# Expert outputs: one plain write per row and a sum at the end, in place of accumulating writes

**Profiler page.** The page is one execution under the profiler, slowest core; times in us unless marked ns, Lnnn a source line. Parts: engine busy times, 40 slices in busy tenths (PEclk is TensorE's granted clock), DMA queues, the critical chain, the costliest instruction groups (busy, mean ns, idle before and its releaser), DMA issues.

```text
span 1568.3 us, 30482 instructions
## 1 busy us (share of the span) xinstructions
PE 1394.7 (89%) x10492; PEld 1205.0 (77%) x10492; DVE 775.4 (49%) x1923; ACT 644.2 (41%) x1314; POOL 835.7 (53%) x1049
## 2 busy tenths in 40 slices
PE   5899999985999999999999999936999999999990
PEld 4788888873788887888888887735988888888880
DVE  4777777752256666466666665651222222222230
ACT  1455555552233332333333332213655555555550
POOL 3444444432343544444454443445888888888872
PEclk9999999996999999999999999977999999999995
DMA  9622222304200001011100000052455455455457
GB/s 327 228 94 94 90 94 93 108 14 143 109 15 21 21 22 22 21 21 21 21 21 21 20 14 15 14 118 67 82 84 85 83 83 84 85 82 84 85 79 120
DMA packets 85054, 113.92 MB, mean 73 GB/s; under 512 B 14737, under 2 KB 66578, under 8 KB 84690
## 3 DMA queue, kind: packets, MB, share of 16 engines
q0 software_dynamic: 36000, 42.36, 16.5%
q1 hardware_dynamic: 44338, 65.98, 13.3%
q10 hardware_dynamic: 4608, 4.20, 0.8%
HBM read 75.80 MB, written 40.90 MB: 74 GB/s over the span
## 4 chain that ended last, share of the span: by engine, by line
PE 55%; DMA 27%; issue 5%; ACT 4%; SPq 3%; POOL 2%; DVE 2%; ACTq 0%; POOLq 0%; DVEq 0%
PE ps L1472 18%; PE ps L1479 17%; DMA odd_out<-work,slot_rows 13%; DMA out<-work,slot_rows 12%; PE ps L1360 5%; PE ps L1379 3%; ACT expert_d L842 2%; PE ps L1389 2%; PE ps L1425 2%; PE ps L1521 2%; PE ps L1465 1%; DMA recs_dram<-recs 1%; PE ps L1402 1%; POOL recs_dram L770 1%; SPq L526 1%
## 5 line engine op out<-in xcount | busy, mean ns | idle before, releaser
L1601 PE MATMUL ps<-work,fc_w 128*128 128x128 f32 x2304 | 282.5, 276 | 1.0 <-ACT fc_w L957 1.0
L1601 PEld LDWEIGHTS ps<-work,fc_w 128*128 128x128 f32 x2304 | 270.3, 193 | 1.4 <-issue 1.3
L1327 DVE TENSOR_TENSOR work<-work,ps 128x256 f32<-128x256 f32 x144 | 60.7, 422 | 324.2 <-ACT work L965 324.2
L957 ACT ACTIVATE fc_w<-expert_gu 128x1024 f32 x144 | 152.2, 1057 | 48.9 <-issue 48.9
L800 POOL DMA_INDIRECT work<-xm_dram,slot_rows x144 | 141.7, 984 | 51.7 <-issue 39.0
L703 POOL TENSOR_TENSOR b_var<-b_mv,eps_col 128x2 f32<-128x2 f32 x48 | 9.9, 206 | 298.9 <-DVE b_mv L1098 225.8
L770 POOL DMA_INDIRECT recs_dram<-recs x128 | 131.1, 1024 | 54.5 <-issue 46.6
L1618 PE MATMUL ps<-expert_d,work 128*128 x576 | 148.3, 380 | 0.1
L947 ACT ACTIVATE work<-ps 128x256 f32<-128x256 f32 x144 | 55.1, 383 | 176.1 <-PE ps L1609 176.1
L810 POOL DMA_INDIRECT odd_out<-work,slot_rows x72 | 114.3, 1587 | 24.1 <-issue 22.9
L810 POOL DMA_INDIRECT out<-work,slot_rows x72 | 114.3, 1588 | 24.0 <-issue 21.7
(11 more groups left out here) (200 smaller groups left out, 2588.1 us busy)
## 6 DMA issues: line engine op xcount, KB each, us to landing
expert_gu<-in_x SPq DMA_DIRECT2D x32, 384.0 KB, 3.1
expert_gu<-in_xT SPq DMA_DIRECT2D x32, 384.0 KB, 3.6
expert_gu<-in_expert_gu SPq DMA_DIRECT2D x1, 8192.0 KB, 24.8
odd_out<-zeros SPq DMA_DIRECT2D x1, 4224.0 KB, 21.1
h_dram<-work ACTq DMA_DIRECT2D x32, 128.0 KB, 1.7
work<-h_dram SPq DMA_DIRECT2D x32, 128.0 KB, 2.8
xm_dram<-work SPq DMA_DIRECT2D x32, 128.0 KB
out<-work SPq DMA_DIRECT2D x32, 128.0 KB, 2.4
```

Source lines behind the costliest of these rows:

```text
L957: act.activation(w_now[:, j % 2].rearrange("p k n -> p (k n)"), expert_gu[:, bass.ds(e_of, 1), :, :].rearrange("p e k n -> p (e k n)"), AC ...
L1327: dve.tensor_tensor(hT[:, j % G].rearrange("p k t -> p (k t)"), act_g[:, j % G, :], ps[:, b, FE:2 * FE], ALU.mult).then_inc(d_read["gu"], 1)
L1601: ins = pe.matmul(ps[:, b, c * P:(c + 1) * P], w_now[:, j % 2, k, c * P:(c + 1) * P], xgT[:, j % G, k, :], start=(k == 0), stop=(k == KD - 1))
```

**Starting point.**

- median of three runs: 1570.65 us
- the profiled execution: its own time / its span: 1570.07 us / 1568.3 us
- PE, PEld, DVE, ACT, POOL busy, share of the span: 89%, 77%, 49%, 41%, 53%
- granted TensorE clock in the third stage, 1300 to 1400 us: 1.00
- PE, DVE, ACT, POOL busy in those 100 us: 93.2, 28.4, 56.5, 80.8 us
- first gather of the third stage begins to move: 1070.6 us
- last matmul of the third stage ends: 1529.0 us
- last accumulating write of a tile lands: 1537.5 us
- four adds of odd_out to out issued / end of span: 1538.9 to 1544.3 / 1568.3 us
- DMA queues: software (q0), hardware (q1), share of 16 engines: 16.5%, 13.3%
- HBM traffic: 75.80 MB read, 40.90 MB written
- TensorE's wait for the loads of the second group, at 50 us: 1.3 us

**Task.**

```python
x = hidden_states.reshape(-1, D)
topk_idx, tw = _route(x, router_w, bias)                  # 4 of 16 experts, and their weights
combine = (jax.nn.one_hot(topk_idx, E, dtype=tw.dtype) * tw[..., None]).sum(1)
h = jnp.einsum('td,edf->etf', x, gate_w)
u = jnp.einsum('td,edf->etf', x, up_w)
y = jnp.einsum('etf,efd->etd', jax.nn.silu(h) * u, down_w)
routed = jnp.einsum('etd,te->td', y, combine)
sh = jax.nn.silu(x @ sh_gate_w) * (x @ sh_up_w) @ sh_down_w
return (routed + sh).reshape(hidden_states.shape)         # and the caller adds h
```

**Patch.**

`odd_out` and its zeroing go, as do the four adds at the end. Each record now carries 4 x token + choice number in place of the token, so that every choice of every token has a row of its own in `y_dram` (16,384 rows and 256 spare ones). GpSimd writes the weighed rows there by a plain indirect DMA; the gather uses the same number shifted right by two. A write still waits for the one two tiles back. After the last tile eight steps of 512 tokens follow: SP loads 2 MB of `y_dram` and 0.5 MB of `out`, VectorE sums the four rows of each token and adds them to the row of `out`, ScalarE's queue stores them. Two sets of buffers are used in turn, in the place of the expert weights; the load of step n waits for the sum and the store of step n - 2. The diff, cut:

```diff
@@ -36,8 +36,10 @@
 GD = 8
 assert SLOT_TILES % GD == 0
 BLOCKS = TOKENS // P
-C_CONSTS = 14
-COMBINE = 4
+C_CONSTS = 15
+SUMS = 2
+WIDE = 4
+SUM_STEPS = TOKENS // (P * WIDE)
 PAD_ROWS = P
 FS = 512
 KS = FS // P
@@ -192,7 +194,7 @@
 
         recs_dram = dram("recs_dram", ((EXPERTS * BLOCKS + 1) * P, 2))
 
-        odd_out = dram("odd_out", (TOKENS + PAD_ROWS, DIM))
+        y_dram = dram("y_dram", (TOKENS * TOP + 2 * P, DIM))
         out = io["out"]
 
 
@@ -299,11 +301,13 @@
         zeros = sb("zeros", [P, DIM])
         tile_expert = sb("tile_expert", [P, SLOT_TILES], I32)
         slot_rows = sb("slot_rows", [P, SLOT_TILES], I32)
+        slot_dest = sb("slot_dest", [P, SLOT_TILES], I32)
         slot_w = sb("slot_w", [P, SLOT_TILES])
         pad_recs = sb("pad_recs", [P, P, 2])
         rank_no = sb("rank_no", [P, TOP, EXPERTS])
         token_row = sb("token_row", [P, TILES])
         tile_no = sb("tile_no", [P, SLOT_TILES])
+        dump_row = sb("dump_row", [P, SLOT_TILES])
         my_tile = sb("my_tile", [P, 2])
         first_rec = sb("first_rec", [P, EXPERTS])
         recs = sb("recs", [P, 2, H, TOP, 3], I32)
@@ -330,6 +334,10 @@
         act_g = in_d2.take([P, G, FE])
         hT = in_d2.take([P, G, KFE, P])
         y = in_d2.take([P, G, DIM])
+        in_sum = Shelf(expert_gu[:].rearrange("p e k n -> p (e k n)"))
+        y_of = in_sum.take([P, SUMS, WIDE, TOP, DIM])
+        rest = in_sum.take([P, SUMS, WIDE * DIM])
+        y_sum = in_sum.take([P, SUMS, WIDE * DIM])
         w_now = fc1_w[:].rearrange("p a (k n) -> p a k n", k=KD)
 
         ps = psum("ps", [P, 8, 512])
@@ -452,13 +458,14 @@
         recs_done = sem("recs_done")
         recs_scattered = sem("recs_scattered")
         recs_free = sem("recs_free")
-        blocks_known = sem("blocks_known")
-        experts_known = sem("experts_known")
+        tables_known = sem("tables_known")
         slot_recs_in = sem("slot_recs_in")
         slot_recs_turned = sem("slot_recs_turned")
         rows_done = sem("rows_done")
         w_copied = sem("w_copied")
-        combined = sem("combined")
+        y_loaded = [sem(f"y_loaded{j}") for j in range(SUMS)]
+        summed = sem("summed")
+        sum_stored = [sem(f"sum_stored{j}") for j in range(SUMS)]
         gathered = [sem(f"gathered{j}") for j in range(G)]
         act_g_done = sem("act_g_done")
         added = [sem(f"added{j}") for j in range(G)]
@@ -537,9 +544,6 @@
                          pad_recs[0:1].rearrange("p x c -> p (x c)")).then_inc(recs_begun, 16)
             sp.dma_start(xm_dram[TOKENS:, :], zeros[:]).then_inc(zeros_stored, 16)
             sp.dma_start(out[TOKENS:, :], zeros[:]).then_inc(zeros_stored, 16)
-            sp.dma_start(odd_out.rearrange("(p r) d -> p r d", p=P),
-                         zeros[:].unsqueeze(1).to_broadcast([P, (TOKENS + PAD_ROWS) // P, DIM])
-                         ).then_inc(zeros_stored, 16)
             b_row(fc2_b[:], io["fc2_b"])
             b_row(v_b[:], io["v_b"])
             sp.dma_start(u_b[:], io["u_b"]).then_inc(b_weights_in, 16)
@@ -604,6 +608,22 @@
                 sp.wait_ge(h4_stored[j], 16 * ITEMS + 16)
                 sp.wait_ge(xm_stored[j], 16 * ITEMS + 16)
 
+            sp.wait_ge(d_written["down"], SLOT_TILES)
+            for k in range(G):
+                sp.wait_ge(added[k], 16 * SLOT_TILES // G)
+            for n in range(SUM_STEPS):
+                rows = slice(n * P * WIDE, (n + 1) * P * WIDE)
+                if n >= SUMS:
+                    sp.wait_ge(summed, n - SUMS + 1)
+                    sp.wait_ge(sum_stored[n % SUMS], 16 * (n // SUMS))
+                sp.dma_start(y_of[:, n % SUMS].rearrange("p q k d -> p (q k d)"),
+                             y_dram[TOP * n * P * WIDE:TOP * (n + 1) * P * WIDE, :]
+                             .rearrange("(p r) d -> p (r d)", r=TOP * WIDE)).then_inc(y_loaded[n % SUMS], 16)
+                sp.dma_start(rest[:, n % SUMS, :], out[rows, :].rearrange("(p q) d -> p (q d)", q=WIDE)
+                             ).then_inc(y_loaded[n % SUMS], 16)
+            for k in range(SUMS):
+                sp.wait_ge(sum_stored[k], 16 * (SUM_STEPS // SUMS))
+
         @block.gpsimd
         def _(pool):
             pool.memset(mix_w[:], 0.0).then_inc(mix_zeroed, 1)
@@ -649,9 +669,10 @@
             iota(next_rec[:], [[BLOCKS * P, EXPERTS]], 0, 0)
             for i in range(2):
                 pool.wait_ge(c_consts, 10 + i)
-                iota(token_row[64 * i:64 * i + 64, :], [[2, TILES]], i, PATCHES)
+                iota(token_row[64 * i:64 * i + 64, :], [[2 * TOP, TILES]], TOP * i, TOP * PATCHES)
             pool.wait_ge(c_consts, 12)
-            iota(pad_recs[:, :, 0], [[1, P]], TOKENS, 0)
+            iota(pad_recs[:, :, 0], [[1, P]], TOP * TOKENS, 0)
+            iota(dump_row[:].rearrange("p (a b) -> p a b", b=2), [[0, SLOT_TILES // 2], [P, 2]], 0, 0)
             pool.memset(pad_recs[:, :, 1], 0.0).then_inc(c_consts, 1)
             pool.memset(half_col[:], 0.5).then_inc(pool_setup, 1)
             pool.memset(one_neg[:], -1.0).then_inc(pool_setup, 1)
@@ -782,7 +803,7 @@
 
                 pool.wait_ge(h4_stored[j], 16 * ITEMS + 16)
                 pool.wait_ge(xm_stored[j], 16 * ITEMS + 16)
-            pool.wait_ge(blocks_known, 1)
+            pool.wait_ge(tables_known, 1)
             for c in range(2):
                 pool.indirect_dma_start(slot_recs[:, c, :], None, recs_dram.rearrange("(b x) c -> b (x c)", x=P),
                                         bass.IndirectOffsetOnAxis(ap=block_rows[:, c:c + 1], axis=0)
@@ -790,7 +811,7 @@
 
 
             pool.wait_ge(rows_done, 2)
-            pool.wait_ge(zeros_stored, 48)
+            pool.wait_ge(zeros_stored, 32)
 
             def gather(g, j):
 
@@ -807,19 +828,13 @@
                 pool.wait_ge(d_read["down"], t + 1)
                 at_least(pool, added[(j - 2) % G], (g * 2 + ((j - 2) // G + 1)) * 16)
                 pool.sem_inc(pool_fence, 1)
-                pool.indirect_dma_start(out if j % 2 == 0 else odd_out,
-                                        bass.IndirectOffsetOnAxis(ap=slot_rows[:, t:t + 1], axis=0),
-                                        y[:, j % G, :], None, compute_op=ALU.add).then_inc(added[j % G], 16)
+                pool.indirect_dma_start(y_dram, bass.IndirectOffsetOnAxis(ap=slot_dest[:, t:t + 1], axis=0),
+                                        y[:, j % G, :], None).then_inc(added[j % G], 16)
 
             pipeline(pool, D_TURNS, GD, [(gather, 0), (add_out, 6)], peel=D_TURNS)
 
             for k in range(G):
                 pool.wait_ge(added[k], 16 * SLOT_TILES // G)
-            for k in range(COMBINE):
-                rows = slice(k * (TOKENS // COMBINE), (k + 1) * (TOKENS // COMBINE))
-                pool.dma_start(out[rows, :], odd_out[rows, :], accum_op=ALU.add,
-                               max_dma_last_dim=4 * DIM).then_inc(combined, 16)
-            pool.wait_ge(combined, 16 * COMBINE)
 
         @block.scalar
         def _(act):
@@ -948,7 +963,7 @@
                                ).then_inc(d_read["xgT"], 1)
 
             act.wait_ge(experts_in, 32)
-            act.wait_ge(experts_known, 1)
+            act.wait_ge(tables_known, 2)
 
             def weights_of(g, j):
                 t = g * GD + j
@@ -965,6 +980,13 @@
                 act.activation(act_g[:, j % G, :], ps[:, b, 0:FE], ACT.Silu).then_inc(act_g_done, 1)
 
             pipeline(act, D_TURNS, GD, [(x_turned, X_LAG), (weights_of, X_LAG), (gated, GU_LAG)], peel=D_TURNS)
+
+            for n in range(SUM_STEPS):
+                act.wait_ge(summed, n + 1)
+                act.dma_start(out[n * P * WIDE:(n + 1) * P * WIDE, :].rearrange("(p q) d -> p (q d)", q=WIDE),
+                              rest[:, n % SUMS, :]).then_inc(sum_stored[n % SUMS], 16)
+            for k in range(SUMS):
+                act.wait_ge(sum_stored[k], 16 * (SUM_STEPS // SUMS))
 
         @block.vector
         def _(dve):
@@ -1237,8 +1259,10 @@
                 at_least(dve, recs_free, item(g, j) + 1)
                 recs_f = recs[:, j % 2].bitcast(F32)
                 dve.tensor_reduce(recs_f[:, :, :, 2], picked[:], AX.X, ALU.add).then_inc(recs_done, 1)
-                dve.tensor_copy(recs_f[:, :, :, 1], token_row[:, span(item(g, j) * H, H)].unsqueeze(2)
-                                .to_broadcast([P, H, TOP])).then_inc(recs_done, 1)
+                dve.tensor_tensor(recs_f[:, :, :, 1], token_row[:, span(item(g, j) * H, H)].unsqueeze(2)
+                                  .to_broadcast([P, H, TOP]),
+                                  rank_no[:, :, 0].unsqueeze(1).to_broadcast([P, H, TOP]), ALU.add
+                                  ).then_inc(recs_done, 1)
                 at_least(dve, recs_done, item(g, j) * 3 + 2)
                 assert choosing.n == 24, choosing.n
 
@@ -1303,7 +1327,7 @@
             do(dve.tensor_tensor(my_block[:], my_block[:], my_start[:], ALU.subtract))
 
```

(21 more changed lines are left out.)

**Forecast.** GpSimd bounds the last stage, then TensorE; the sum at the end costs more than the stage gains. 1570.65 - 42 - 3 - 1.5 + 0.5 + 53 = 1578 us; predicted 1577, range 1559 to 1592.

**Outcome.** The kernel now needs 1.3% more time.

The changed kernel takes 1589.41 us (median of four runs, 1587.45 to 1594.10) and the kernel before 1570.26 us beside it (1564.82 to 1571.62). The ratio is 1.0133, 95% interval 1.010 to 1.0166: slower by 19 us. The quotient of the two medians is 1.0122, inside the interval. The profiled execution took 1587.45 us, its span is 1585.6 us, 17.3 us more than the span of before.

What follows compares the result with a forecast made beforehand.

Steps and rivals of the forecast that it cites:

- What bounds the stage: Third stage: GpSimd sets the pace at 3.17 us a tile; with plain writes it needs 2.60, and TensorE limits at 2.87.
- The stage's gain, 42 us: Third stage, 144 tiles: 0.31 us saved on nearly every tile, slow first tiles kept, 42 us in all.
- The drain, 3 us: Behind the last matmul: the 8.5 us of writes that wait for each other should lose about 3 us.
- the start, 1.3 us: Kernel start: TensorE's 1.3 us wait for the second group's loads goes with the zeroing of odd_out.
- The added VectorE operations in front of the stage: Ahead of the third stage: three small VectorE operations add 0.5 us.
- The tail, 84 us: Last landed write to end: eight steps of 9 to 10 us and some 8 us make 84 us, 53 more than before.
- the point given: Whole kernel: the predicted time of 1577 us.
- The traffic, "75 us alone": Sum at the end: 25.2 MB of loads and stores, at the expert load's 338 GB/s, take 75 us alone.
- The way to the other side: Tail: large descriptors stream well above 338 GB/s, sums hide behind them; tail 68 us, kernel 1562; faster by over 0.2%: 0.29.

**Why the change made the kernel slower, and what of the prediction held.**

The main cause: the change replaces the accumulating writes, which GpSimd issues, by plain ones. It gains 42.5 us by it in the stage and its drain (the time from the last matmul to the last landed write), and 2.5 us of the trace's difference lie ahead of the stage. But the sum at the end takes 93.1 us where the four accumulating transfers took 30.8, and the loss of 62.3 us exceeds the gain. With plain writes put into the kernel before, and its end kept (its output leaves out part of the sum), the kernel took 1528.8 us beside 1573.5; so the end alone turns a gain of 45 us into a loss of 19.

**What bounds the stage** (GpSimd's 3.17 us a tile, TensorE next at 2.87): right. Before, GpSimd was full: 80.8 us busy in 100 and 64 times 0.30 us of issue, which leaves nothing for a wait on a landed write. In the changed kernel TensorE is busy for all 100.00 of 100 us, at the granted clock of 1.00 (2.4 GHz) that it had before. GpSimd is busy for 67 of 100 us where it was for 80.8. The plain write costs it 0.98 us, not 1.59; the prediction took 1.02 from the scatter of records.

**The stage's gain, 42 us:** 37.7 in the trace. The 0.31 us a tile was right, but it was counted for too many tiles: before, TensorE went at 2.87 us a tile too from 1080 to 1143 us of the trace, some 23 tiles, until GpSimd's backlog reached it, and 0.31 us on the other 121 are 37.5. The changed kernel's 420.7 us are 144 x 2.87 = 413.3 and 7.4 of start.

**The drain, 3 us, and the start, 1.3 us** (1.5 in the sum)**:** 4.8 us and, at the first matmul group after 60 us, 1.34 us (61.51 in place of 62.85); TensorE's wait for the loads at 50 us stands in both traces with the zeroing (1.3 and 1.9 us) and in none of the six without it. The 1.34 us themselves can be chance, as that group began between 60.98 and 64.24 us in those six. The added VectorE operations in front of the stage, taken at 0.5 us, cost 0.6: from the end of the last matmul ahead of the stage to the first gather it is 2.02 us, and was 1.41. The stage began 2.5 us earlier, but that difference means little: over the eight traces it began between 1065.3 and 1076.1 us, and the six with the changed kernel's code ahead of it span all of that. No run here explains the spread.

**The tail, 84 us:** 93.1, the term that was most mis-sized, and most of the reason why the time came out 12 us above the point given, though within the range. The mechanism was named, a set of buffers that must be loaded, summed and stored before it is loaded again, but the load and VectorE's part were taken too short. A step took 10.3 us, not the 9 to 10 of the forecast: issue 0.4 (2 forecast), load 8.6 (7.5), VectorE 8.3 (5 to 8), store 3.2 (3 to 4), halved for two sets. So the too long issue hid part of what the other two were short by. Eight steps cost about 7 us more than at the 9.5 that give 84, and the first load with the last sum and store about 2 more than the 8 allowed. The strided reduction of 4,096 elements alone took 7.08 us. Of the 12 us by which the time passed the point, the traces have 9 in the tail and 4 in the stage; the drain and the start gave some 3 back, and the kernel landed 3 us inside the upper end of the range.

**The traffic, "75 us alone":** too long. The 338 GB/s behind it are 8.4 MB over the whole time from issue to landing, 24.8 us. While that load was in full flow, the kernel before already moved over 390 GB/s; its stretches, in the columns us, PE, PEld, DVE, ACT, POOL busy, granted clock, DMA share, GB/s:

```profile
385.00:390.00 5.00, 4.59 (x11) 3.70 (x12) 1.38 (x4) 2.41 (x4) 3.06 (x8) 0.50 1.01 392
390.00:395.00 5.00, 4.93 (x23) 3.98 (x21) 0.00 (x0) 1.78 (x6) 2.53 (x2) 0.98 1.05 408
395.00:400.00 5.00, 4.14 (x19) 3.67 (x20) 0.00 (x0) 0.81 (x2) 0.00 (x0) 1.00 1.05 411
```

At the 428 GB/s that the sum reached later, the same 25.2 MB take 59 us. The 75 us were no term of the sum, which went by the turn of the buffers.

**The way to the other side,** a tail of 68 us with everything behind the transfers: it did not happen with two sets, but the mechanism exists. With four sets of buffers and contiguous additions the tail took 68.1 us, at 428 GB/s, and the kernel 1570.4 us, 0.9974 (0.9951 to 0.9998) of the kernel before. That is about where eight steps of this size end, by an estimate: at 428 GB/s the 25.2 MB need 59 us, and behind the last landed load 8.2 us more pass, for the last sum and its store.

**What sets the tail.** The load of step n waits for the store of step n - 2, as both use the same rows' buffer, so the DMA engines have too little to do between steps (busy for 0.71 to 0.77 of the time). Three readings were told apart. It is not the traffic alone, since four sets move the same bytes in 78.4 us, or 68.1 with additions. It is not VectorE alone: a step's VectorE work cut from 8.3 to 5.0 us changed next to nothing (92.5 us), since the stores then began earlier in the other set's load and landed in 7.1 us, not 3.2. The largest part is the wait of the load for the store: with more buffers for the stored rows alone, so that the load no longer waits for the store two steps back, the tail fell to 84.2 us, and then the same cut on VectorE brought it to 73.7. The rest, 5.6 to 5.8 us, came off with four sets for the loaded rows too. The first form of this theory, in which a shorter VectorE share shortens the turn by as much, was wrong: it held the landing times of the transfers fixed, and here they were not: the same 512 KB store took 3.2 or 7.1 us, the same load 8.6 or 11.1.

**What to carry to other kernels.**

Before an accumulating indirect write is replaced, price what must do the adding instead: here 0.61 us of GpSimd's time a tile was saved, of which TensorE could use 0.3, and 25.2 MB of loads and stores stand at the end, behind everything, in place of four adds of 1 MB each. In a loop of load, compute and store on few buffers, give the stored tile more buffers than the loaded one, or store from a tile that the load doesn't write (not tried here), before making the compute faster; a faster compute step may only move the store into the next load. And take the landing times for such an estimate from transfers that overlap as they will, and a rate from a stretch in which the DMA engines are full, not from issue to landing.

**What the runs showed of the hardware.**

- An accumulating indirect write of 128 rows of 1 KB kept GpSimd busy for 1.59 us, a plain one for 0.98, as long as a gather of the same size (0.96 to 0.98). DMA engines were busy for 0.27 of the changed kernel's third stage and for 0.50 before, at similar rates (92 and 84 GB/s).
- A VectorE reduction over runs of four elements 1 KB apart, 4,096 in and 1,024 out in fp32, took 7.08 us. Three additions over runs of 256 neighbouring elements do the same in 3 x 1.225 = 3.7 us. The Trainium skill, "VectorE: DVE Perf Modes", section "The perf-mode tier table (the rule you actually need)", puts `tensor_reduce` at the 1x rate. An estimate from that page's 0.96 GHz is 4.3 us for 4,096 elements; the trace disagrees, with 7.08 us, and the measurement decides. The same page, section "The TRN2 errata — SBUF-src ops pay a fixed extra latency per instruction", gives an fp32 `tensor_tensor` as (N + 151) / 0.96 ns, an estimate of 1.224 us for 1,024 elements; the trace agrees, with 1.225.
- A store of 512 KB landed in 3.2 us when it began 6.7 us after the issue of a 2.5 MB load, and in 7.1 us when it began 4.2 us after it; the load then took 11.1 us in place of 8.6.
- Loads of 16 KB a partition with stores beside them moved 428 GB/s while the DMA engines were kept full. A single load of 8 MB in the kernel before came to 338 GB/s from issue to landing, with 392 to 411 in its middle.
